# A decoder of six residual blocks over four batch places: the loop body cut at another point of the chain, and every engine's order written by another planner

## The chip, the cores and the metric

The kernel runs on one core of a Trainium2 chip. The metric is device microseconds (us) of one execution, from its first to its last instruction and what lies around it. Executions of the kernel before took 8432.12, 8434.49 and 8440.28 us; the median, 8434.49 us, is the time before. The profiled execution is a separate one.

The engines are named as in the profile: PE is TensorE (matmuls), PEld its weight loads, DVE is VectorE, ACT is ScalarE, POOL is GpSimd, SP issues the DMAs.

## The reference

Input `x` is 64 sequences of 128 tokens by 128 channels, in float32, and `ctx_1024` 64 contexts of 120 rows. Six blocks follow one another, each as `x = layernorm(x + block(x))`:

```python
x = ln(x + ssd_mixer(x))            # 4352 channels, conv of 4 taps and SiLU, 32 heads with decays, gate, projection
x = ln(x + cross_attention(x, ctx)) # 16 heads of 8, key mask
x = ln(x + moe(x))                  # top 2 of 8 experts, SiLU(g) * v, 256 wide
x = ln(x + causal_attention(x))     # 16 heads; the softmax runs over all keys, the causal mask comes after it
x = ln(x + decoder_layer(x, ctx))   # a value projection, ln, cross attention of 8 heads, ln, relu MLP of 512, ln
x = ln(x + cells(x))                # six attention cells, 8 heads, each over earlier nodes, then ln
```

Every sequence is independent of the others, and inside one sequence nearly everything is a chain: the mixer needs all of its convolution before its heads, and cell c needs the node of cell c - 1.

## The kernel before

**Tiling.** A trip of the loop handles four sequences, one in each of four places (`SLOTS = 4`, index `s`), so there are 16 trips. All weights stay in SBUF. Each place has its own part `big[:, s]` of 32 tiles of 128x128, its own `y`, `x_N` (the residual), statistics and so on. `chain()` lists the work of one place as some 120 items `(kind, what, lag)`: 9 convolution jobs `conv` (8 of four tiles of 128 channels, `conv 0` of two) with their `conv_silu`, `dt`, `z`, `cum`, then `turn_xs`, four `ssd` steps with `ssd_out`, `gated`, `mixer_out`; then the attention, expert, MLP items; then six cells (`qkv, scores, edges, turn_m, probs, pv, turn_v, turn_o, project` each), `turn_node`, `add_x5` and the last `norm` ("x6"). An item may use several engines: PE fills a PSUM bank, ACT or DVE reads it, POOL finishes. The lag says how many items back the last needed one lies.

**The mixer.** A `conv` job: PE puts four products in a bank (L720, as most matmuls, which pass through one helper), ACT writes tap 3 with bias (`conv_heads`, L1049), DVE adds three taps for each of four tiles (`conv_taps`, L1374, 12 instructions; 6 for `conv 0`), and only then the bank is free. ACT's tanh (L1060) and two POOL products (L1232, L1233) make the SiLU. An `ssd` step uses four banks: decays (ACT exponential) and B*C products, multiplied on DVE (`decay_products`, L1402, two instructions), and `ssd_out` accumulates in the one `acc` bank; so one place at a time goes through its four steps.

**The order.** The planner `schedule()` runs when the kernel is built. It places whole items, one after the other, with durations from `engine_times`. Among the items whose parts could all start within 0.3 us of the soonest (`NEAR`), it takes the one of the place with the most work left, corrected by a table `URGENCY` per kind and by `MIXER_LEAD`: until the heads of the mixer, each place is moved 30 us ahead of the next one. Parts on ACT, DVE and POOL may go into earlier gaps of those engines. Each engine's instructions are then written out in the order of the planned starts (`engine_order`), and each engine executes in that order whatever happens. PSUM: seven banks (`RING`) are handed out strictly in turn, by the order of jobs on PE (`TURN`); a job waits until the job seven before it has been read.

**The trip's ends.** `Fori(0, TRIPS)` runs on each engine. At its end every engine drains and raises `engines_done`. SP waits for the last norms of all four places, stores `y` in one DMA (L676), waits until it has landed, waits for the engines, clears the semaphores and lets the engines go (`store_and_clear`, L671 to L681). Then it loads the residual `x_N` (L684). `x_in_T` of the next trip is loaded when all four places are through the mixer, the context when all are through the keys of the second cross attention. POOL first turns the masks (L1185, L1186). PE issues nine matmuls of 512 columns (`WARM_UP`) before the first product of a trip.

Of the kernel before, what the change touches and what calls it, by code (L numbers as in the profile page):

```python
# [21 lines left out]
ALU = mybir.AluOpType  # L22
# [43 lines left out]
RESIDUAL = {name: i + 1 for i, name in enumerate(n for names in BACKGROUND.values() for n in names if n)}  # L66
# [50 lines left out]
def chain():  # L117
# [44 lines left out]
    yield from normed("x1")  # L162
    yield from attention(CROSS0)
# [24 lines left out]
def engine_times(kind, what):  # L188
# [13 lines left out]
    if kind == "causal_p":  # L202
        return ("pool", 0, 5.1),
# [21 lines left out]
    if kind == "conv":  # L225
        return ((("pe", 0, 0.43), ("act", 0.65, 0.69), ("dve", 0.9, 1.56)) if what == 0 else
                (("pe", 0, 0.87), ("act", 1.1, 1.38), ("dve", 1.6, 3.12)))
    if kind == "conv_silu":
# [10 lines left out]
        "turn_o": (("pe", 0, 0.11), ("act", 0.3, 0.16)),  # L239
        "gate": (("pe", 0, 0.05), ("dve", 0.42, 0.75)),  # L240
# [12 lines left out]
def psum_jobs(kind, what, s):  # L253
# [23 lines left out]
    elif kind == "experts_down":  # L277
# [6 lines left out]
NEAR = 0.3  # L284

MIXER_LEAD = 30.0
LEAD = 0.0
# [5 lines left out]
def schedule():  # L293

    items = list(chain())
    held_for = [engine_times(kind, what) for kind, what, _ in items]
    banks_of = [len(list(psum_jobs(kind, what, 0))) for kind, what, _ in items]
    heads_from = items.index(("ssd", 0, 2))  # L300
    on_tensor = ["pe" in {e for e, *_ in times} for times in held_for]
    cost = [sum(t for _, _, t in times) for times in held_for]
    left = [sum(cost[k:]) for k in range(len(items) + 1)]
    busy = dict(pe=[], act=[], dve=[], pool=[])
    ends = [[] for _ in range(SLOTS)]
    released = [0.0] * RING
    silus, sums = [0.0, 0.0], [0.0, 0.0]
    last = {}
    turns = 0

    def gap(engine, at, t):

        spans = busy[engine]
        if engine == "pe":
            return max(at, spans[-1][1]) if spans else at
        k = len(spans)
        while k and spans[k - 1][1] > at:
            k -= 1
        for a, b in spans[k:]:
            if at + t <= a:  # L320
                break
            at = max(at, b)
        return at

    def times(s):

        kind, what, lag = items[len(ends[s])]
        done = ends[s][:max(0, len(ends[s]) - lag + 1)]
        at = max(done) + HOP if done else 0.0
        banks = banks_of[len(ends[s])]  # L330
        out = []
        nominal = 0.0
        for engine, wait, t in held_for[len(ends[s])]:
            nominal += wait
            at += wait
            if engine == "pe":
                for k in range(banks):
                    at = max(at, released[len(released) - RING + k] - k * t / banks)
            if kind in ("conv_silu", "experts_up") and engine in ("act", "pool"):
                at = max(at, silus[-2] if engine == "act" else 0, last.get(("silu", engine), 0))  # L340
            if kind == "conv" and engine == "act":
                at = max(at, last.get(("conv", engine), 0))
            if kind == "ssd" and engine == "act":
                at = max(at, sums[-2])
            at = gap(engine.strip("~"), at, t)
            out.append((engine, at, at + t, at - nominal))
        return out

    def place(s):

        kind, what, _ = items[len(ends[s])]
        held = times(s)
        for engine, at, end, _ in held:
            busy[engine.strip("~")].append((at, end))
            if engine != "pe":
                busy[engine.strip("~")].sort()
            for name, kinds in (("silu", ("conv_silu", "experts_up")), ("conv", ("conv",))):
                if kind in kinds:
                    last[name, engine] = end
        end = max(t for e, _, t, _ in held if e[0] != "~")  # L360
        if kind == "dt":
            unread[s] = len(released)
        if kind == "z":
            released[unread.pop(s)] = end
        released.extend([end] * banks_of[len(ends[s])])
        if kind in ("conv_silu", "experts_up"):
            silus.append(next(t for e, _, t, _ in held if e == "pool"))
        if kind == "ssd_out":
            sums.append(end)
        ends[s].append(end)  # L370
        return (kind, what, s), {e.strip("~"): t for e, t, *_ in held}

    unread = {}
    while True:
        choices = []
        for s in range(SLOTS):
            while len(ends[s]) < len(items) and not on_tensor[len(ends[s])]:
                yield place(s)
                turns += items[len(ends[s]) - 1][0] == "gated"
            k = len(ends[s])  # L380
            if k < len(items) and on_tensor[k] and (items[k][:2] != ("ssd", 0) or turns == s):
                lead = MIXER_LEAD if k < heads_from else LEAD
                order = -left[k] - lead * (SLOTS - s) - URGENCY.get(items[k][0], 0)
                choices.append((max(t for *_, t in times(s)), order, s))
        if not choices:
            if all(len(e) == len(items) for e in ends):
                return
            continue
        soonest = min(choices)[0]
        yield place(min((c for c in choices if c[0] <= soonest + NEAR), key=lambda c: c[1:])[2])  # L390


PLAN = list(schedule())


def engine_order(engine):

    return [item for item, starts in sorted(PLAN, key=lambda p: p[1].get(engine, min(p[1].values())))]


def order_of(kinds, engine="pe"):

    return {item: i for i, item in enumerate(x for x in engine_order(engine) if x[0] in kinds)}


CONV, SSD = (order_of((kind,)) for kind in ("conv", "ssd"))
SILU = order_of(("conv_silu", "experts_up"), "act")
JOBS = [job for item in engine_order("pe") for job in psum_jobs(*item)]
TURN = {job: (i % RING, i // RING + 1) for i, job in enumerate(JOBS)}


def build_decoder(nc, d, out):
    slots = range(SLOTS)
    ctx = ExitStack()
    with ctx:
# [163 lines left out]
        x_loaded = sem("x_loaded")  # L579
        res_loaded = sem("res_loaded")  # L580
        ctx_loaded = sem("ctx_loaded")
        stored = sem("stored")
        go = {e: sem("go_" + e) for e in ("pe", "act", "dve", "pool")}

        dve_step = sem("dve_step")
# [30 lines left out]
        def arrived(eng, job):  # L616

            b, n = TURN[job]
            eng.wait_ge(bank_full[b], n)
            return bank[b]  # L620
# [1040 lines left out]
```

## Time and profile before

| | |
|---|---|
| median of three | 8434.49 us |
| the profiled execution | 8439.32 us |
| its span | 8437.5 us, mean granted TensorE clock 0.872 |
| instructions | 193258 |
| PE, DVE, ACT, POOL busy | 77%, 60%, 50%, 38% of the span |
| DMA queues | 44.60 MB over the span, 5 GB/s |

A busy share is the union of the time in which the engine had an instruction. The granted clock is 1.00 at 2.4 GHz and 0.50 at 1.2 GHz. "idle before <- X" is idle time of an engine ended by X. A row of a timeline merges neighbouring instructions of one kind.

### The profile page before, as it was taken

The numbers are of one execution on the slowest core, as the hardware profiler recorded it, in microseconds if no ns is written. First come the engines' busy times: TensorE is split into PE (matmuls) and PEld (weight loads), VectorE is DVE, ScalarE is ACT, GpSimd is POOL, SyncE is SP. The second block draws the span as 40 slices with busy tenths as digits, with TensorE's granted clock in tenths as the row PEclk, the third lists the DMA queues.
The fourth block names the chain that finished last, engine by engine and source line by source line (L and its number), as shares of the span: only waits on it lengthen the run. The fifth ranks groups of instructions, "written<-read, shape, count | busy, mean of one in ns | idle before, by whom it ended". The sixth has DMA issues, their size and how long they took to land. (4 is left out here: it accounts for less than half of the span.)

```text
span 8437.5 us, 193258 instructions
## 1 busy us (share of the span) xinstructions
PE 6470.4 (77%) x74984; PEld 5178.1 (61%) x74984; DVE 5027.1 (60%) x16662; ACT 4248.6 (50%) x12048; POOL 3221.2 (38%) x3944
## 2 busy tenths in 40 slices
PE   5877868788687786868868688687887768777687
PEld 4656656566565665656656566565665656656566
DVE  6547475474754747557475574755647556475564
ACT  4355453544535545454554545545455454454544
POOL 4415244152441524415254252442524425144351
PEclk8988978889798997989979899787998989889898
DMA  1000000000000000000000000000000000000000
GB/s 70 4 4 3 3 4 4 4 3 3 4 4 4 3 3 4 4 4 3 3 5 3 4 3 3 5 3 4 3 3 5 3 4 3 3 5 3 4 2 3
DMA packets 22397, 44.60 MB, mean 5 GB/s; under 512 B 5672, under 2 KB 16304, under 8 KB 20784
## 3 DMA queue, kind: packets, MB, share of 16 engines
q1 hardware_dynamic: 21424, 31.27, 1.2%
q8 instruction: 654, 10.72, 0.5%
q14 instruction: 319, 2.61, 0.1%
HBM read 27.07 MB, written 4.19 MB: 4 GB/s over the span
## 5 line engine op out<-in xcount | busy, mean ns | idle before, releaser
L720 PE MATMUL bank<-big 32*128 32x120 f32 (+6 forms) x20006 | 1592.5, 347 | 398.4 <-POOL big L1233 222.8
L1374 DVE SCALAR_TENSOR_TENSOR big<-bank,cols,big 128x127 f32<-128x127 f32 (+2 forms) x6144 | 1604.1, 342 | 388.3 <-ACT big L1049 388.2
L1197 POOL TENSOR_SCALAR rstd<-mv 128x1 f32<-128x1 f32 x640 | 151.6, 237 | 3855.0 <-DVE mv L1557 2193.0
L720 PEld LDWEIGHTS bank<-big 32*128 32x128 f32 (+3 forms) x20006 | 1043.2, 199 | 716.7 <-issue 454.9
L1461 DVE TENSOR_REDUCE top_score<-bank 128x2 f32<-128x256 f32 (+3 forms) x2304 | 939.1, 471 | 700.2 <-PE bank L720 698.0
L1232 POOL TENSOR_TENSOR tanh_v<-tanh_v,big 128x512 f32<-128x512 f32 x768 | 978.9, 1275 | 394.3 <-ACT tanh_v L1060 380.4
L720 PE MATMUL bank<-x_in_T,in_w 128*128 128x128 f32 x4608 | 810.6, 336 | 261.8 <-DVE big L1374 241.4
L1233 POOL TENSOR_TENSOR big<-tanh_v,big 128x512 f32<-128x512 f32 x768 | 974.3, 1269 | 60.2
L1049 ACT ACTIVATE big<-bank,cols 128x128 f32<-128x128 f32 x2048 | 766.1, 475 | 453.3 <-PE bank L720 452.9
L720 PEld LDWEIGHTS bank<-x_in_T,in_w 128*128 128x128 f32 x4608 | 717.7, 239 | 337.5 <-DVE big L1374 269.8
L1130 ACT ACTIVATE big<-bank 128x256 f32<-128x256 f32 (+2 forms) x2048 | 675.1, 416 | 405.9 <-PE bank L720 405.3
L720 PE MATMUL bank<-big,cell_w 128*128 128x128 f32 x3840 | 672.9, 301 | 65.5 <-ACT big L1139 30.0
L720 PE MATMUL bank<-top_T,shape_c 32*128 32x128 f32 (+1 forms) x11264 | 636.2, 286 | 0.0
L1467 DVE RECIPROCAL inv<-bank 128x8 f32<-128x8 f32 (+1 forms) x576 | 123.6, 215 | 842.4 <-PE bank L948 841.6
L720 PEld LDWEIGHTS bank<-big,cell_w 128*128 128x128 f32 x3840 | 516.7, 195 | 174.1 <-issue 54.2
L720 PEld LDWEIGHTS bank<-top_T,shape_c 32*128 32x128 f32 (+1 forms) x11264 | 563.2, 190 | 42.6 <-issue 23.3
L720 PE MATMUL bank<-big,up_w 128*128 128x128 f32 x4096 | 492.9, 277 | 43.2 <-DVE big L1506 43.2
L720 PEld LDWEIGHTS bank<-big,up_w 128*128 128x128 f32 x4096 | 469.8, 192 | 58.5 <-DVE big L1506 58.5
L720 PE MATMUL bank<-causal_h,ident_h 128*128 128x512 bf16 x656 | 285.5, 471 | 256.4 <-issue 185.8
L1111 ACT ACTIVATE big<-bank,cell_bias 128x128 f32<-128x128 f32 x1152 | 339.7, 369 | 265.3 <-PE bank L720 265.3
L1506 DVE SCALAR_TENSOR_TENSOR big<-bank,cols,big 128x128 f32<-128x128 f32 x1024 | 287.7, 343 | 286.7 <-POOL big L1233 286.7
L720 PE MATMUL bank<-big,head_values 128*17 128x128 f32 (+2 forms) x11264 | 423.2, 277 | 28.9 <-POOL big L1223 17.4
(172 smaller groups left out, 11204.8 us busy)
## 6 DMA issues: line engine op xcount, KB each, us to landing
x_in_T<-in_x_T SPq DMA_DIRECT2D x16, 256.0 KB, 2.6
big<-in_prep SPq DMA_DIRECT2D x1, 4096.0 KB
x_N<-in_x SPq DMA_DIRECT2D x16, 256.0 KB, 3.5
out_x<-y SPq DMA_DIRECT2D x16, 256.0 KB, 2.3
ctx_T<-in_ctx_T SPq DMA_DIRECT2D x16, 240.0 KB, 2.5
in_w<-in_w_in SPq DMA_DIRECT2D x1, 2320.0 KB
up_w<-in_up SPq DMA_DIRECT2D x1, 2048.0 KB
misc_w<-in_misc SPq DMA_DIRECT2D x1, 1860.0 KB
```

The costliest lines, as they stand in the source:

```text
L720: return pe.matmul(o, lhsT, rhs, start=start, stop=stop, skip_group_check=True)
L1049: ins = act.activation(v[:, t, :], b[:, t * P:(t + 1) * P], ACT.Identity, scale=col("taps", TAPS * ch + TAPS - 1), bias=col("conv_b", ch))
L1111: act.activation(dst, b[:, i * TOK:(i + 1) * TOK], ACT.Identity, bias=cell_bias[:, i, a.cell:a.cell + 1])
L1130: ins = act.activation(to, sc, ACT.Exp, scale=what.scale)
L1197: link(pool.tensor_scalar(rstd[:, s, 0:1], mv[:, s, 1:2], 1e-6 if name == "node" else 1e-5, None, ALU.add))
L1232: link(pool.tensor_tensor(th, th, u, ALU.mult))
L1233: pool.tensor_tensor(u, th, u, ALU.add).then_inc(silu_done, 1)
L1374: ins = dve.scalar_tensor_tensor(out=v[:, t, back:], in0=b[:, t * P:(t + 1) * P - back], scalar=col("taps", TAPS * ch + TAPS - 1 - back), ...
L1461: read_out(dve.tensor_reduce(tops(s, a, j), b, AX, ALU.max), job)
L1467: link(dve.reciprocal(inv[:, s, 0:a.heads], both[:, :, a.dh]))
L1506: ins = dve.scalar_tensor_tensor(out=ht, in0=b[:, t * P:(t + 1) * P], scalar=col("e2", 4 * what + t), in1=ht, op0=ALU.add, op1=ALU.mult)
```

## The change

1. **Where the body is cut.** The chain of each place is cut ahead of `qkv` of the sixth cell (`SPLIT`, the same for all four places). A loop body holds the older sequence's part from there on (sixth cell, `turn_node`, `add_x5`, norm "x6") and, behind it, the newer sequence's part up to the fifth cell's `project`. Three bodies are written out: FILL (newer only), STEADY (15 times in the loop), DRAIN (older only). In `needs`, a newer item needs all older items of its own place, and nothing of other places. On ACT the first newer item of a place waits for its norm "x6"; DVE's `mixer_out` waits for the place's residual and store.
2. **The planner.** It places one engine's part of an item at a time: always the part that can start soonest; among equal starts, the one whose item has the longest path (with times and lags) to the end of the body. `URGENCY` is empty; `NEAR`, `MIXER_LEAD` and the filling of earlier gaps are gone. PE keeps the chain's order inside a place. A `conv` is two DVE parts of two tiles (6 instructions each; `conv 0` remains one part), a `causal_p` four POOL parts, and other items may go between them. The order of the places in the heads is free (`ssd_rank`).
3. **PSUM banks.** A job takes the bank that is free soonest, not the next in turn. A job of four banks starts only when four are given back.
4. **Transfers per place.** `x_in_T`, context and masks, residual and output are loaded and stored for each place, with a semaphore each: at the start of a body those of `x_in_T` and of the context for the next sequences (16 DMAs), the residual after the statistics of "x6", the store after its norm. At a body's end SP waits for all of them and for the engines, clears and lets go. The masks are turned by POOL per place, in an item `mask` after the norm "x1".
5. The nine warm-up matmuls are in FILL alone.

```diff
+SPLIT = [INDEX[at] for at in (("qkv", CELLS[5]), ("qkv", CELLS[5]), ("qkv", CELLS[5]), ("qkv", CELLS[5]))]
+def is_new(item, s):
+    return INDEX[item] < SPLIT[s]
...
-HOP = 0.2
-NEAR = 0.3
-MIXER_LEAD = 30.0
-URGENCY = dict(ssd=-30, turn_xs=-100, gate=30, experts_up=-100, turn_comb=400, ssd_out=-400,
-               lin2=30, pv=-400, edges=100, lin1=400, qkv=-30, probs=-30, dt=30, experts_down=-30)
+URGENCY = dict()
...
+    for s, items in enumerate(sequences):
+        new = [is_new(item[:2], s) for item in items]
+        first_new = new.index(True) if True in new else len(items)
+        needs.append([range(max(first_new if new[k] else 0, k - items[k][2] + 1)) for k in range(len(items))])
+        length = [0.0] * (len(items) + 1)
+        for k in range(len(items) - 1, -1, -1):
+            at, end = 0.0, 0.0
+            for engine, wait, t in parts[s][k]:
+                at += wait
+                end = end if engine[0] == "~" else max(end, at + t)
+            length[k] = end + HOP + max([length[j] for j in range(k + 1, min(len(items), k + 13)) if k in needs[s][j]], default=0)
+        path.append(length)
...
+        if engine == "pe":
+            if any(end[s][j] is None and not began[s][j] and parts[s][j][0][0] == "pe" for j in range(k)):
+                return None
+            if (kind, what) == ("ssd", 0) and (in_ssd is not None or padded[len(gated_end)] != s):
+                return None
...
+            free = sorted(b for b in bank_free if b is not None)
+            if len(free) < banks_of[s][k]:
+                return None
+            for j in range(banks_of[s][k]):
+                at = max(at, free[j] - j * t / banks_of[s][k])
...
+                    choices.append((at, -path[s][k] - URGENCY.get(items[k][0], 0), s, k, engine))
...
+        at, _, s, k, engine = min(choices)
...
+        self.sequences = [(ITEMS[SPLIT[s]:] if older else []) + (ITEMS[:SPLIT[s]] if newer else []) for s in range(SLOTS)]
...
+FILL, STEADY, DRAIN = Body(False, True), Body(True, True), Body(True, False)
...
+            def end_body(body):
+                for s in slots:
+                    if body.newer:
+                        sync.wait_ge(x_loaded[s], 16)
+                        sync.wait_ge(ctx_loaded[s], 48)
+                        sync.wait_ge(res_loaded[s], 16)
+                    if body.older:
+                        sync.wait_ge(stored[s], 16)
+                sync.wait_ge(engines_done, 4)
+                sync.sem_clear(trip_sems)
+                for name in go:
+                    sync.sem_inc(go[name], 1)
...
-                for _ in range(WARM_UP if job == JOBS[0] else 0):
+                    for _ in range(WARM_UP if body is FILL and job == body.jobs[0] else 0):
...
+                    if body.older and is_new(here[0], s) and s not in started:
+                        act.wait_ge(x_norm[s], body.norm_count(s, "x6"))
+                        started.add(s)
...
+            emit(FILL)
+            with act.Fori(0, TRIPS - 1):
+                emit(STEADY)
+            emit(DRAIN)
...
+                    if kind == "mask":
+                        if is_new(here[0], s):
+                            pool.wait_ge(ctx_loaded[s], 48)
+                            pool.wait_ge(y_stats[s], body.stats_count(s, "x1"))
                         pool.tensor_copy(key_mask[s], mask_u8[:, s, :]).then_inc(mask_turned[s], 1)
+                        pool.tensor_scalar(key_off[:, s, :], mask_u8[:, s, :], -1.0, None, ALU.add).then_inc(mask_ready[s], 1)
...
-                    tiles = conv_tiles(c)
+                    tiles = list(enumerate(conv_tiles(c)))[2 * part:2 * part + 2]
...
-                        dve.wait_ge(res_loaded, 16)
+                        dve.wait_ge(res_loaded[s], 16)
+                        if body.older:
+                            dve.wait_ge(stored[s], 16)
```

## Rows read from the trace of the kernel before

**Rows 1.** The page: busy us, share of the span and instructions of each engine.
```profile
PE 6470.4 (77%) x74984; PEld 5178.1 (61%) x74984; DVE 5027.1 (60%) x16662; ACT 4248.6 (50%) x12048; POOL 3221.2 (38%) x3944
```
**Rows 2.** The output tile: its stores, ns min/median/max, first and last start us.
```profile
L676 SPq DMA_DIRECT2D out_x<-y x16: 400/412/425, 577.2 to 8434.1; - x16
```
**Rows 3.** Windows of a middle trip: us, then busy of each engine, granted clock, DMA.
```profile
3695.00:3719.80 24.80, 9.01 (x75) 5.36 (x73) 10.89 (x38) 3.83 (x14) 6.31 (x16) 0.65 0.00 1
3719.80:3732.60 12.80, 3.98 (x10) 1.46 (x11) 0.00 (x0) 1.28 (x1) 1.63 (x2) 0.50 0.17 47
3735.40:3798.30 62.90, 31.61 (x164) 26.41 (x163) 54.61 (x213) 47.60 (x114) 35.15 (x33) 0.67 0.00 1
3798.30:3893.00 94.70, 79.91 (x861) 61.56 (x861) 83.67 (x272) 53.87 (x125) 61.75 (x60) 0.91 0.01 1
3893.00:4103.00 210.00, 168.81 (x2025) 140.01 (x2026) 120.00 (x373) 84.91 (x244) 96.12 (x136) 0.91 0.02 4
4103.00:4212.80 109.80, 99.21 (x1475) 78.56 (x1471) 42.36 (x135) 70.03 (x243) 0.00 (x0) 1.00 0.01 2
```
**Rows 4.** Timeline over a trip's end: start, duration us, instruction, idle before it.
```profile
3705.26 1.41 DVE L1461 TENSOR_REDUCE top_score<-bank 128x2 f32<-128x256 f32 x4
3706.82 0.45 PE L907 MATMUL bank<-shape_c,top_score 128*128 128x128 f32 x1 [7.85 <-DVE top_score L1461]
3714.85 0.35 DVE L1487 SCALAR_TENSOR_TENSOR big<-bank,rows,big 128x128 f32<-128x128 f32 x1 [1.86 <-PE bank L720]
3719.29 0.35 DVE L1331 TENSOR_SCALAR y<-y,mv,rstd 128x128 f32<-128x128 f32 x1 [0.99 <-POOL rstd L1199]
3719.79 0.41 SPq L676 DMA_DIRECT2D out_x<-y  x1
...
3723.11 0.34 SPq L684 DMA_DIRECT2D x_N<-in_x  x1
...
3726.32 1.46 PE L720 MATMUL bank<-causal_h,ident_h 128*128 128x512 bf16 x3 [10.52 <-issue]
3730.08 2.72 PE L720 MATMUL bank<-causal_h,ident_h 128*128 128x512 bf16 x6 [2.30 <-issue]
3732.59 1.22 PE L720 MATMUL bank<-x_in_T,in_w 128*128 128x128 f32 x8
3735.39 3.17 DVE L1374 SCALAR_TENSOR_TENSOR big<-bank,cols,big 128x127 f32<-128x127 f32 x12 [15.75 <-ACT big L1049]
```
**Rows 5.** Windows of L1374 alone (convolution taps), then of L1402 alone.
```profile
3735.40:3798.30 62.90, 52.60 (x203) 0.67 0.00 1
3798.30:3873.00 74.70, 53.98 (x207) 0.91 0.01 1
...
3798.30:3893.00 94.70, 20.52 (x32) 0.91 0.01 1
```
**Rows 6.** Timeline of the mixer: a two-tile conv on DVE; heads on PE.
```profile
3756.62 1.63 DVE L1374 SCALAR_TENSOR_TENSOR xs_T<-bank,cols,xs_T 128x127 f32<-128x127 f32 x6
...
3798.38 1.87 PE L720 MATMUL bank<-big 64*128 64x128 f32 x14 [5.13 <-POOL big L1233]
...
3886.15 0.39 PE L720 MATMUL bank<-causal_h,ident_h 128*128 128x512 bf16 x1
...
3889.25 1.16 PE L720 MATMUL bank<-big,misc_w 128*128 128x128 f32 x8
```
**Rows 7.** Waits of PE, 3793 to 3893, then 3893 to 4103: us, times, longest.
```profile
PE bank L720 <- POOL big L1233: 13.9, 4, 5.1
...
PE bank L975 <- DVE comb L1520: 8.4, 2, 7.1
```
**Rows 8.** Windows of L1487 alone (a cell's last instruction), cells and trip's end.
```profile
4103.00:4213.00 110.00, 6.42 (x19) 1.00 0.01 2
3689.00:3720.00 31.00, 1.66 (x5) 0.71 0.01 2
```

More of the change, by code:

```diff
@@ L283 @@
 HOP = 0.2
-NEAR = 0.3
-MIXER_LEAD = 30.0
-LEAD = 0.0
-URGENCY = dict(ssd=-30, turn_xs=-100, gate=30, experts_up=-100, turn_comb=400, ssd_out=-400,
-               lin2=30, pv=-400, edges=100, lin1=400, qkv=-30, probs=-30, dt=30, experts_down=-30)
[L293 to L313, printed above, removed]
-        if engine == "pe":
[L315 to L373, printed above, removed]
@@ L374, in schedule @@
     while True:
         choices = []
[L376 to L384, printed above, removed]
@@ L406 @@
[L406 to L409, printed above, removed]
+        for s, items in enumerate(sequences):
+            waiting = [k for k in range(len(items)) if end[s][k] is None][:14]
+            for k in waiting:
+                at = ready(s, k)
+                if at is not None:
+                    engine = parts[s][k][len(began[s][k])][0].strip("~")
+                    choices.append((at, -path[s][k] - URGENCY.get(items[k][0], 0), s, k, engine))
@@ new lines, in schedule @@
+        if (kind, what) == ("ssd", 0) and engine == "pe":
+            in_ssd = s
+        if len(began[s][k]) < len(parts[s][k]):
+            continue
+        end[s][k] = max(a + t for a, (e, _, t) in zip(began[s][k], parts[s][k]) if e[0] != "~")
+        if kind == "dt":
+            held["z", s] = held.pop((s, k))
+        free = held.pop((s, k), []) + (held.pop(("z", s)) if kind == "z" else [])
+        last = parts[s][k][-1][2] if parts[s][k][-1][0][0] != "~" else 0.0
+        for j, b in enumerate(free):
+            bank_free[b] = end[s][k] - (len(free) - 1 - j) * last / len(free)
@@ L818, in ssd_outputs @@
                     ins.then_inc(ssd_read, 1)
[L820 removed]
+                for kind, what, s, part in body.turns["pe"]:
+                    here[0] = (kind, what)
                     if kind in ("edges", "qkv", "scores", "turn_m", "probs", "pv", "turn_v", "turn_o", "project"):
@@ L1165, in _ @@
                 end_trip(act, "act")
+            emit(FILL)
+            with act.Fori(0, TRIPS - 1):
+                emit(STEADY)
+            emit(DRAIN)
         @block.gpsimd
@@ L1238, in _ @@
                 end_trip(pool, "pool")
+            emit(FILL)
+            with pool.Fori(0, TRIPS - 1):
+                emit(STEADY)
+            emit(DRAIN)
         @block.vector
@@ L1561, in _ @@
                 end_trip(dve, "dve")
+            emit(FILL)
+            with dve.Fori(0, TRIPS - 1):
+                emit(STEADY)
+            emit(DRAIN)
 def _host_layout(a):
```

389 lines of the change are left out of this document (257 added, 132 removed).

## The prediction, made before the kernel was run

> **What bounds the kernel now.** I read the page's busy shares first. PE leads with 77%, and no engine is full [rows 1]. The stores come 523.8 us apart (577.2 to 8434.1 us in 15 intervals) [rows 2], so the kernel is 16 equal trips, and one trip has to be understood. The windows of a middle trip [rows 3] show four stretches with different limits:
>
> - 3735 to 3798 us: only convolution. DVE is busy 54.6 of 62.9 us, PE half, at a granted clock of 0.67. DVE bounds.
> - 3798 to 3893 us: the heads run beside the second half of the convolution. DVE 83.7 of 94.7 us, PE 79.9: both near full.
> - 3893 to 4103 us: attention, experts, decoder layer. PE 168.8 of 210 us, the others about half or less. PE bounds, with 41 us of holes that come from chains of four places only.
> - 4103 to 4213 us: cells. PE 99.2 of 109.8 us at full clock.
>
> Then the end of a trip, seen one trip earlier: from 3695.0 to 3719.8 us PE is busy 9.0 us at a clock of 0.65, and from 3719.8 to 3732.6 us it does nothing but warm-up. The timeline [rows 4] tells why. One place is a cell behind the other three. Its scores lie ready, but DVE has the three other places' last norms, each with a round trip to POOL, ahead of them in its order: the reduction comes at 3705.26, and PE has stood for 7.85 us. Then this place goes through its cell alone, at the low clock, until 3719.6. The store must land, SP clears, and PE's first instruction comes 3.2 us after SP's next DMA (3723.11 to 3726.32), with another stop of 2.30 us after three matmuls. First product 3732.59, first tap on DVE 3735.39. So 40.4 us of each trip (3695.0 to 3735.4) hold little.
>
> **The change part by part.** I count the change of one trip's time, then the first and the last body.
>
> *The trip's end, removed:* 40.4 us. Work inside it that stays: PE's 9.0 us were mostly at half clock, so about 5 us at full clock, 5.5 us at the cell stage's share (99.2/109.8) [rows 3].
>
> *The new body end, added.* It lies between the fifth and the sixth cell. (a) The last place's fifth cell drains. The lone place shows the upper end: 3706.82 to 3715.2, 8.4 us at half clock [rows 4]. The lower end is 0. The planner gives equal starts to the place with the longest path, which keeps places in step, so others fill most of it: 3 us. (b) SP clears and lets go. The gap of 3.3 us from store to next issue contains the store's landing; the store is no longer last in a body, so I estimate 1 us (0 to 3.3). (c) PE's restart, 3.2 + 2.3 = 5.5 us, stays: it depends on no data. (d) PE comes back at the low clock without warm-up: its first few us of work take twice as long, 3 us (0 to 5). Sum 12.5 us.
>
> The row's restart of 5.5 us comes with a DMA share of 0.17 where the work itself moves almost nothing [rows 3]. The Trainium skill ("Runtime: NRT & Kernel Launch", section on instruction fetch mechanics) says that a taken branch whose target is out of the fetched pages stalls the engine on a fetch. That speaks against hopes for a free body end: STEADY still branches back 14 times, and by the rule and by the row alike the 5.5 us stay; without such a stall the sum would be 5.5 us per trip lower.
>
> *Sixth cell to convolution.* A place's convolution must wait for its own norm "x6". From the cell's last DVE instruction to the end of that norm it is 3714.85 to 3719.64, 4.8 us; from the first product to the first tap 2.8 us (3732.59 to 3735.39) [rows 4]. The other places' cells cover about 4 us of these 7.6: 3.6 us exposed (0 to 7.6).
>
> Sum of the ends: -40.4 + 5.5 + 12.5 + 3.6 = -18.8 us per trip.
>
> *The mixer.* Here the new priority costs something. Convolution items have a longer path than any `ssd` item of any place, the 30 us lead between places is gone, and an `ssd` step needs four free banks while waiting convolutions take each bank as it comes. So I expect the four places to go through the convolution in step, and the heads to start when about three jobs are left. Before, half of the taps (207 of 410) ran beside the heads [rows 5]. DVE's work: a tile pair costs 1.63 us [rows 6], a job of four tiles in two parts 3.26 against 3.17 in one [rows 4]. 32 x 3.26 + 4 x 1.63 = 110.8 us. DVE's other mixer work is 54.6 + 83.7 - 52.6 - 54.0 - 20.5 = 11.2 us, half of it (dt, cumulative sums) before the heads: 5.6. Less three jobs, 9.8: the heads start 106.6 us after the first tap, against 62.9 now. Then 16 steps. With PE undisturbed a step takes 3889.25 - 3886.15 = 3.1 us [rows 6], 49.6 us, and I allow 2 us at each of three changes of place: 55.6. Now the heads take 94.7 us, 5.9 a step, because DVE is full and PE waits for POOL (13.9 us in four waits [rows 7]). New mixer 162.2 us against 157.6: +4.6. Bounds: 3.1 to 5.9 us a step, so 0 to +45 us (below nothing only if places do spread, -10 us).
>
> *Middle and cells.* PE's holes there, 41.2 us in 210, could shrink by banks out of turn or grow, since the order of 120 items changes throughout. No row shows the new order. Bounds -20 us (half the holes) to +20 us (as many again); I take 0, because the one wait there that is large, 7.1 us for the gates' result [rows 7], is a chain that all places enter together, and the new priority keeps them together too. The sixth cell costs what a cell costs now, 109.8 us for 19 to 20 of its last instructions [rows 8], 22 us for four places.
>
> *At nothing:* the transfers per place. 16 DMAs at a body's start take SP some 16 x 0.4 us (length of the rows of SP [rows 4]), and the sixth cell's 22 us cover them; what is queued behind them on SP is only the residual and store after "x6". Without that cover PE would wait some 7 us for `x_in_T` of the last place. The waits of `mixer_out` on DVE for residual and store come 160 us after these are issued; if they were late, all of DVE's later taps would stand. The ACT wait for "x6" has the other places' cell work queued behind it, but the plan itself puts newer items behind "x6". The masks, three small POOL instructions a place, lie in a stretch where POOL is busy 96 of 210 us [rows 3].
>
> Period: 523.8 - 18.8 + 4.6 = 509.6 us.
>
> *First and last body.* The first tap of the first trip is at 577.2 - 523.8 + (3735.4 - 3719.8) = 69.0 us. FILL lacks a body end, a sixth cell and its link to the convolution: 509.6 - 12.5 - 22 - 3.6 = 471.5. Fifteen bodies: 7644. DRAIN: 12.5 + 22 + 4.8 and 3 for the store: 42. Sum 8226.5 us of span; the profiled execution lies 1.8 us above its span and 4.8 above the median, so 8224 us in terms of the median.
>
> **The rivals.**
>
> *Better order (A).* The planner also fills the middle. For it: 41 us of PE holes in 210, and 14.8 in the heads. Against: the chains and POOL's work are as long as before. At 17 us a trip it gives 8224 - 16 x 17 = 7950 us.
>
> *Heads behind the convolution (B), the slower side.* Place: the mixer. If a step doesn't reach 3.1 us because four of seven banks, the exponential and the DVE products bind it, or because heads that start all late leave PE idle first, the loss passes the gain. It decides at a mixer of 157.6 + 18.8 = 176.4 us, that is at (176.4 - 106.6 - 6)/16 = 4.0 us a step. At 4.6 us the mixer takes 186.2, the trip 533.6, the kernel 8224 + 16 x 24.0 = 8608 us; at today's 5.9 us some 8940. For it: no row shows four steps on end at 3.1 us. Against: the two that are undisturbed do it.
>
> *The straggler comes back (C).* The planner's durations are nominal; if one place is again a cell behind at the new cut, 12 to 15 us of the gain are gone, and the trip is about where it was: 8440 us.
>
> **How the numbers follow.** My forecast 0.42 (own range 8130 to 8330), A 0.20, B 0.27, C 0.11. The range for 8 in 10 goes into A and B: 7940 to 8580. A difference under 0.2% can't be told from no change here. Faster: 0.42 + 0.20 + 0.03 of C = 0.65. Same 0.07, of C and the near side of B. Slower 0.28.
>
> **What would show it.** In the windows of a steady body: PE's hole at the body's end about 10 us instead of 38; a DVE-bound stretch with PE half idle of about 105 us instead of 63; behind it heads with PE over 0.9 busy and little of L1374's successor among them; the middle at 210 us with PE about 0.80. The forecast is wrong if taps and heads overlap as before (then it is too high by 10 to 40 us a trip less what DVE gives up), if a step of the heads takes over 4 us, or if the middle's PE share moves by more than 0.05.

## The result, and the profile after

The changed kernel takes 8686.44 us (median of three, 8685.85 to 8696.54) against 8434.49 us: a ratio of 1.0301, 95% interval 1.0278 to 1.0324. It is 3.0% slower, where 8224 us, 2.5% faster, was forecast.

The page of the changed kernel, its first lines (span; busy us, share, instructions; busy tenths in 40 slices):

```profile
span 8684.1 us, 193810 instructions
PE 6578.6 (76%) x74849; PEld 5339.0 (61%) x74849; DVE 5004.2 (58%) x16662; ACT 4245.3 (49%) x12033; POOL 3217.4 (37%) x4040
PEclk7987869889698887988978788787887878878788
q1 hardware_dynamic: 56320, 31.29, 1.2%
```

Nothing here says where 250 us went. PE has the same matmuls (less the 135 of the warm-up in 15 trips) and is busy 108 us longer than in [rows 1], at a lower mean clock (0.832 against 0.872); DVE and POOL have the same work. The page can't answer, since its shares average over stages. So I cut one steady body of each kernel at instructions that both have: the last cell instruction before the body's end, the first tap on DVE, the last `ring_l` product of the heads. The windows of the changed kernel between such points (columns as in [rows 3]):

```profile
3799.70:3837.60 37.90, 29.62 (x342) 25.18 (x342) 15.95 (x58) 15.47 (x53) 6.24 (x16) 0.91 0.11 25
3837.60:3890.00 52.40, 27.18 (x124) 23.67 (x124) 45.39 (x178) 44.86 (x109) 28.81 (x29) 0.63 0.02 6
3890.00:3922.00 32.00, 18.33 (x70) 15.63 (x71) 30.74 (x121) 13.67 (x38) 2.60 (x4) 0.50 0.00 1
3922.00:3956.70 34.70, 15.81 (x78) 12.59 (x76) 34.35 (x128) 19.43 (x48) 30.47 (x25) 0.60 0.00 0
3956.70:3971.80 15.10, 0.01 (x2) 0.04 (x2) 0.00 (x0) 3.51 (x7) 14.63 (x13) 0.50 0.00 0
3971.80:4027.80 56.00, 54.72 (x707) 39.37 (x708) 26.89 (x52) 22.67 (x40) 18.78 (x23) 0.95 0.01 2
4027.80:4337.80 310.00, 263.30 (x3355) 216.01 (x3352) 158.24 (x505) 145.65 (x463) 99.30 (x145) 0.92 0.01 2
```

The row to look at is the fifth: for 15.1 us neither PE nor DVE does anything, and POOL is busy 14.6 of them. The third points to its cause: for 32 us POOL, which is so badly missed later, has 2.6 us of work. The timeline of the changed kernel (start, duration, instruction, idle before) shows both ends of this and the body's end:

```profile
3798.93 0.79 DVE L1624 SCALAR_TENSOR_TENSOR big<-bank,rows,big 128x128 f32<-128x128 f32 x2 [0.23 <-PE bank L794]
3800.80 0.35 SPq L718 DMA_DIRECT2D x_in_T<-in_x_T  x1
...
3803.90 1.65 PE L794 MATMUL bank<-big,cell_w 128*128 128x128 f32 x6 [4.57 <-issue]
...
3837.59 4.71 DVE L1508 SCALAR_TENSOR_TENSOR big<-bank,cols,big 128x127 f32<-128x127 f32 x18 [0.22 <-ACT big L1159]
...
3892.09 0.72 POOL L1354 TENSOR_TENSOR xs_T<-tanh_v,xs_T 128x256 f32<-128x256 f32 x1
...
3895.55 15.46 DVE L1508 SCALAR_TENSOR_TENSOR big<-bank,cols,big 128x127 f32<-128x127 f32 x60 [0.63 <-ACT big L1159]
...
3921.44 1.16 ACT L1170 ACTIVATE tanh_v<-big 128x512 f32<-128x512 f32 x2
...
3922.16 1.27 POOL L1353 TENSOR_TENSOR tanh_v<-tanh_v,big 128x512 f32<-128x512 f32 x1 [29.35 <-ACT tanh_v L1170]
...
3927.02 0.28 DVE L1521 COPY cum_sum<-bank 96x128 f32<-96x128 f32 x1
...
3931.95 24.68 DVE L1508 SCALAR_TENSOR_TENSOR big<-bank,cols,big 128x127 f32<-128x127 f32 x96
...
3970.38 1.26 POOL L1354 TENSOR_TENSOR big<-tanh_v,big 128x512 f32<-128x512 f32 x1
...
3971.79 1.62 PE L794 MATMUL bank<-big 64*128 64x128 f32 x11 [22.86 <-POOL big L1354]
...
3973.87 1.29 DVE L1536 TENSOR_TENSOR ring_l<-bank,ring_l 128x512 f32<-128x512 f32 x2 [17.24 <-PE bank L794]
```

Read downwards: DVE does 60 taps in one piece at 3895.6, and as many after 3911. POOL has no SiLU to do from 3892.8 to 3922.2. The cumulative sums (`cum`) of the places come on DVE at 3927.0, behind 312 of the 408 taps of the four places; 96 are left. From about there on POOL has one SiLU after the other, the last tap passes at 3956.6, and PE waits 22.86 us for a SiLU before it multiplies the first B and C. The kernel itself doesn't let a SiLU wait for the sums: the tanh at 3921.44 runs 5.6 us ahead of them. It stands so late because the planner placed it behind them, and ACT executes in the planned order. In the kernel before, the same wait was 5.1 us at the first heads, and the heads then ran beside the taps [rows 6, 7].

In one table, each kernel's steady trip in three pieces (us, from the timelines; the trip is their sum):

| kernel | cells' end to first tap | first tap to last heads product | from there to the cells' end | trip | median us |
|---|---|---|---|---|---|
| before | (with the third) | 154.7 | 369.1 | 523.8 | 8434 |
| changed | 37.9 | 190.2 | 310.0 | 538.1 | 8686 |

Before, the last product of the heads in this trip ended at 3890.1. The 523.8 us are the mean distance of the stores, and 369.1 us is what is left of it beside this trip's mixer. So the cut and everything around it brought 369.1 - 347.9 = 21.2 us a trip, and the mixer lost 35.5. The trips differ by a few us: over all 15 intervals from first tap to first tap the mean is 538.6 us against 523.7. That makes some 224 of the 247 us by which the span grew; the rest lies outside these intervals, most of it behind the first tap of the last trip (535 us to the end against 514).

### The profile page after: what moved, and what is told of

Same layout as the page of the kernel before. It is cut to its first block and busy times, and to the rows that moved or that the text cites. A ratio compares the mean times of both kernels' runs of the same rounds, so it can differ in the third digit from the quotient of the medians.

```text
span 8684.1 us, 193810 instructions
## 1 busy us (share of the span) xinstructions
PE 6578.6 (76%) x74849; PEld 5339.0 (61%) x74849; DVE 5004.2 (58%) x16662; ACT 4245.3 (49%) x12033; POOL 3217.4 (37%) x4040
## 2 busy tenths in 40 slices
DMA packets 57277, 44.37 MB, mean 5 GB/s; under 512 B 30328, under 2 KB 55296, under 8 KB 55680
## 5 line engine op out<-in xcount | busy, mean ns | idle before, releaser
L794 PE MATMUL bank<-big 32*128 32x120 f32 (+6 forms) x20006 | 1511.2, 346 | 631.7 <-POOL big L1354 365.9
L794 PEld LDWEIGHTS bank<-big 32*128 32x128 f32 (+3 forms) x20006 | 991.8, 194 | 915.1 <-issue 604.9
L794 PE MATMUL bank<-x_in_T,in_w 128*128 128x128 f32 x4608 | 964.9, 383 | 578.4 <-DVE big L1508 563.2
L794 PEld LDWEIGHTS bank<-x_in_T,in_w 128*128 128x128 f32 x4608 | 856.5, 281 | 676.2 <-DVE big L1508 652.8
L794 PE MATMUL bank<-big,cell_w 128*128 128x128 f32 x3840 | 711.2, 311 | 71.3 <-issue 65.7
L1536 DVE TENSOR_TENSOR ring_l<-bank,ring_l 128x512 f32<-128x512 f32 x512 | 330.0, 686 | 698.8 <-PE bank L794 698.8
L794 PEld LDWEIGHTS bank<-big,cell_w 128*128 128x128 f32 x3840 | 560.2, 209 | 162.7 <-issue 100.0
L794 PE MATMUL bank<-top_T,shape_c 32*128 32x128 f32 (+1 forms) x11264 | 605.2, 290 | 0.0
L1170 ACT ACTIVATE tanh_v<-big 128x512 f32<-128x512 f32 x512 | 323.8, 639 | 501.0 <-POOL big L1354 500.5
L1200 ACT ACTIVATE ring_l<-bank 128x512 f32<-128x512 f32 x512 | 302.0, 595 | 406.6 <-PE bank L794 391.7
```

What stands on the lines that cost most here:

```text
L794: return pe.matmul(o, lhsT, rhs, start=start, stop=stop, skip_group_check=True)
L1170: act.activation(tanh_v[:, i % 2, 0:n * P].rearrange("p (t c) -> p t c", t=n), v, ACT.Tanh).then_inc(tanh_done, 1)
L1200: read_out(act.activation(ring_l[:, 2 * (u % 2) + odd, :], b[:], ACT.Exp), job)
L1536: read_out(dve.tensor_tensor(m, b[:], m, ALU.mult), ("bc", t, s, odd))
```

## The experiments

The theory S after this profile: the planner measures urgency by the length of a chain of items, as if each engine were free for it. `cum` needs only DVE's 1.0 us, but by the lags in `chain()` the plan lets every SiLU from job 3 on start only behind it. The plan sets convolution jobs 3 to 6 of all four places ahead of `cum` on DVE, and 120 taps pass while POOL waits; POOL, which needs some 94 us in the mixer, stands for 29 us and is then the bound. The rival T: the heads are late because DVE's taps and the four free banks bind, and POOL is only busy beside them.

**The sums first.** One entry in the table of the changed kernel.

```diff
-URGENCY = dict()
+URGENCY = {'cum': 100}
```

> The changed kernel with one entry in the planner's table: URGENCY = {'cum': 100}, so that the cumulative sums of a place go ahead of other places' convolution taps on DVE. Theory S (the sums gate the SiLUs): in the changed kernel the SiLUs from job 3 on stand behind the sums in the chain, the sums stand behind some 20 jobs of taps on DVE, POOL idles 29 us and then has a backlog that holds the heads back until 14 us after the last tap. With the sums first the 29 us hole of POOL is gone, the heads start about 110 us after the first tap instead of 133, and the trip loses 18 to 23 us: 8320 to 8400 us. Rival T (taps bind anyway): DVE's taps and the four free banks decide when the heads start; POOL's hole only moves. Then at most 5 us a trip go: 8600 to 8690 us.

Measured: 8416.61 us, ratio to before 0.9982 (0.9972 to 0.9991): 270 us less than the changed kernel, 16 us a trip. The trip's pieces are 38.0, 173.4 and 310.8 us. All of the gain lies in the mixer. Its time misses the expected 8320 to 8400 by 17 us: one hole of POOL shrank where it was expected to go, and PE still waits 10.48 us for a SiLU ahead of the heads. Timeline of POOL and DVE in this run:

```profile
3740.64 0.73 POOL L1357 TENSOR_TENSOR xs_T<-xs_T,z_silu 128x256 f32<-128x256 f32 x1 [22.68 <-ACT xs_T L1150]
...
3782.62 0.73 POOL L1353 TENSOR_TENSOR tanh_v<-tanh_v,xs_T 128x256 f32<-128x256 f32 x1 [14.96 <-ACT tanh_v L1170]
...
3829.62 4.28 DVE L1508 SCALAR_TENSOR_TENSOR big<-bank,cols,big 128x126 f32<-128x126 f32 x16
3838.38 1.29 DVE L1536 TENSOR_TENSOR ring_l<-bank,ring_l 128x512 f32<-128x512 f32 x2 [4.47 <-PE bank L794]
...
3890.69 1.29 DVE L1536 TENSOR_TENSOR ring_l<-bank,ring_l 128x512 f32<-128x512 f32 x2 [1.81 <-PE bank L794]
```

The hole of 29.35 us is now one of 14.96, DVE's pause between taps and heads 4.47 us instead of some 17. T is refuted for these 16 us a trip: a single weight on a 1 us item moved them, with the same taps and the same rule for the banks, and the two other pieces of the trip stayed (37.9 and 310.0 before the edit). For what is left it isn't: the heads' first product on PE now comes 117.7 us after the first tap, 2.4 us behind the last one. The first hole, 22.7 us ahead of the `z` products, is there as before.

**Half of POOL's SiLU left out.** All orders as in the changed kernel. This kernel leaves out the product of tanh and input, so its output is not the reference's; it serves for the time alone.

```diff
-                        link(pool.tensor_tensor(th, th, u, ALU.mult))
+                        if kind == "experts_up":
+                            link(pool.tensor_tensor(th, th, u, ALU.mult))
```

> The changed kernel, all orders as in it, with POOL's first product of each convolution SiLU left out (L1353 for conv_silu; the product of tanh and input is missing in the output). POOL's work per SiLU falls from 2.56 to 1.27 us. Theory S (POOL's backlog after its 29 us hole holds the heads back): POOL catches up with DVE before the last tap, the heads start 3 to 6 us after it instead of 15, so 10 to 12 us a trip go: 8490 to 8530 us. Rival U (the heads start late because of the taps and the four free banks, POOL only happens to be busy): within 40 us of 8686 us.

Measured: 8363.5 us, 323 us under the changed kernel, 19.3 us a trip by the landmarks (518.8 us), all in the mixer (170.5 us, the others 37.9 and 310.5). Rival U (within 40 us of 8686) is refuted. S had the side right and the size too small, 8490 to 8530 us: I had put the heads 3 to 6 us after the last tap, and they come without a pause. DVE in this run:

```profile
3805.71 4.68 DVE L1509 SCALAR_TENSOR_TENSOR big<-bank,cols,big 128x127 f32<-128x127 f32 x18
3811.35 1.29 DVE L1537 TENSOR_TENSOR ring_l<-bank,ring_l 128x512 f32<-128x512 f32 x2 [0.96 <-PE bank L794]
```

The first heads product comes 117.1 us after the first tap (3694.3) instead of 136.3. With DVE's order untouched, POOL's speed moved the start of the heads by 19.2 us. That is the second half of S, and it also shows the limit of the order: even without POOL's backlog the places are in step, PE's first heads product comes 115.0 us after the first tap where the last tap ends at 116.1, and no heads product of DVE runs beside a tap.

**Banks strictly in turn.** The planner takes the next bank, and a job waits for it.

```diff
-            free = sorted(b for b in bank_free if b is not None)
-            if len(free) < banks_of[s][k]:
+            free = [bank_free[(turn_at[0] + j) % RING] for j in range(banks_of[s][k])]
+            if None in free:
                 return None
...
+            held[s, k] = [(turn_at[0] + j) % RING for j in range(banks_of[s][k])]
+            turn_at[0] += banks_of[s][k]
```

> The changed kernel with the seven PSUM banks handed out strictly in turn again, in the planner and so in the kernel; all else as changed. Theory: free choice of banks is not what made the kernel slower; with the banks in turn the heads come a little earlier, because waiting convolutions can't take every bank, but other jobs wait more; 8650 to 8800 us. Rival (bank starvation: a step of the heads needs four free banks and the convolutions take each one): in turn the step gets its place in the row, taps and heads overlap, at least 15 us a trip go: under 8450 us.

Measured: 8532.37 us, neither as expected: 154 us faster than the changed kernel, yet far from the rival's 8450. Pieces 37.4, 179.0, 312.8. The middle isn't slower with banks in turn beyond 2.8 us, so free choice of banks was worth almost nothing behind the mixer; in the mixer it cost 11 us. The first heads product comes 124.6 us after the first tap, right at the last tap, so the rival's picture (overlap of taps and heads) isn't what happened. The trace fits S: with the banks in turn the sums of two places come 54.1 us after the first tap (3772.9), where all four came after 89.4 us in the changed kernel, and POOL's hole of 29.35 us is one of 9.12 and one of 5.59.

```profile
3827.08 0.28 DVE L1522 COPY cum_sum<-bank 96x128 f32<-96x128 f32 x1
...
3857.91 0.29 DVE L1522 COPY cum_sum<-bank 96x128 f32<-96x128 f32 x1
```

No run holds the sums fixed and changes the banks alone, so how much of the 11 us comes this way isn't shown.

**The old planner without its weights.**

```diff
-MIXER_LEAD = 30.0
-URGENCY = dict(ssd=-30, turn_xs=-100, gate=30, ...)
+MIXER_LEAD = 0.0
+URGENCY = dict()
```

> The kernel before with its old planner, but an empty URGENCY table and MIXER_LEAD = 0: the places are no longer set 30 us apart in the mixer and no kind is preferred. Theory (the ordering weights carried the old time): it becomes slower by 10 to 20 us a trip, 8600 to 8750 us, the same size as the loss of the change. Rival (the weights are worth little, the loss is the new planner's own): within 60 us of 8434 us.

Measured: 8494.08 us, ratio 1.0076 (1.0059 to 1.0093). The theory's 8600 to 8750 us is refuted, and the time stands at the very edge of the rival's band (60 us around 8434): in the old planner weights and lead together were worth 60 us, a quarter of the loss. Their absence alone doesn't make the 250 us.

**The cut after the cells.**

```diff
-SPLIT = [... ("qkv", CELLS[5]) four times]
+SPLIT = [... ("turn_node", None) four times]
```

> The changed kernel with the body cut ahead of turn_node instead of ahead of the sixth cell, for all four places: at a body's end stand all six cells, and only the last norms are left to the next body. Theory (the place of the cut is worth what other places' cells cover): the restart of PE now stands alone with the norms and the first products, so the trip gains 2 to 6 us: 8710 to 8790 us. Rival (the cut at the sixth cell is what saves the trip's end, 19 us a trip in the prediction's sum): 8950 us or more. Second rival (its place is indifferent): 8670 to 8700 us.

Measured: 8696.65 us, the second rival: indifferent. Pieces 13.9, 189.2, 336.2; ends and rest together 350.1 us against 347.9 with the cut ahead of the sixth cell. What the new body end saves, it saves at both places. Why isn't separated; by code and trace no place comes a cell late, no store is waited for, and PE starts on real work. Having the sixth cell behind the body's end gives about 1 us a trip as long as all places are in step.

**Heads beside taps.** On top of the sums first.

```diff
+            if kind == "conv" and <convolution jobs that hold a bank> >= 3:   # <...>: in words
+                return None
...
-choices.append((at, -path[s][k] - URGENCY.get(items[k][0], 0), s, k, engine))
+choices.append((at, -path[s][k] - URGENCY.get(items[k][0], 0)
+                - (30 * (SLOTS - s) if <item is new and ahead of ("ssd", 0)> else 0), s, k, engine))
```

> The kernel of the run with the sums first, and two more edits in the planner: at most three convolution jobs hold a bank at a time, so that four are left for a step of the heads, and items ahead of the heads get a lead of 30 us per place. Theory (the places in step and the banks keep taps and heads apart): the first heads start 70 to 80 us after the first tap, the mixer falls from 173 to about 160 us, DVE bounding it, and the kernel comes to 8200 to 8350 us. Rival (PE bounds behind the mixer, what the mixer gives back is waited for later): 8380 to 8430 us, as with the sums first alone.

Measured: 8428.65 us, as with the sums first (8416.61). That lies in the rival's band, but not for its reason: the rival let the mixer get shorter and lose it again behind, and the mixer got no shorter. Theory half right and its price wrong: the first heads product does come 72 us after the first tap, but the last comes at 171.7 (173.4 without the edits). Windows of this run, up to the last tap and behind it:

```profile
3730.80:3856.70 125.90, 71.26 (x416) 58.36 (x416) 114.88 (x431) 87.64 (x209) 89.22 (x78) 0.65 0.01 3
3856.70:3902.50 45.80, 44.06 (x559) 31.80 (x560) 23.01 (x47) 16.01 (x28) 6.77 (x14) 0.92 0.01 2
```

Beside the taps only four of the sixteen steps ran: one place's. Twelve steps are left and take 45.8 us, with PE full. DVE has the same 138 us of work and now lies idle 11 us among the taps. An early start of the first heads is no measure of overlap; what is left after the last tap is.

**A planner with the trace's durations and weights searched over.** At most two convolution jobs with a bank, the lead of 30 us, durations as the trace shows them, and weights found by trying many in the planner. The limit and the lead are written as in the run before, with 2 in place of 3.

```diff
-URGENCY = dict()
+URGENCY = {'cum': 100, 'probs': -10, 'causal_p': 10, 'experts_up': 30, 'gated': -30, 'ssd': 300, 'norm': 10}
...
-        "z": (("act", 0, 0.95), ("pool", 0.95, 1.48)),
+        "z": (("act", 0, 2.3), ("pool", 2.4, 1.48)),
...
-                (("pe", 0, 0.87), ("act", 1.1, 1.38), ("dve", 1.0, 1.75), ("dve", 1.75, 1.75)))
+                (("pe", 0, 0.9), ("act", 1.1, 1.5), ("dve", 1.2, 1.65), ("dve", 1.65, 1.65)))
...
-        return ("act", 0, 0.52), ("pool", 0.7, 1.5 if what == 0 else 2.55)
+        return ("act", 0, 0.64), ("pool", 0.75, 1.5 if what == 0 else 2.6)
```

> As the run with overlap, but at most two convolution jobs with a bank, durations of z, convolution and SiLU in the planner as the trace shows them (z 2.3 us on ACT, taps 1.65 us a part, tanh 0.64 us, SiLU 2.6 us), and weights for seven kinds: ssd 300, cum 100, experts_up 30, causal_p 10, norm 10, probs -10, gated -30. Theory (a planner with honest durations and heads ahead of taps makes the new body pay): heads from 50 us after the first tap on, places spread, mixer about 150 us or less exposed, holes of PE behind it partly filled; 7800 to 8100 us. Rival (order in the middle can't be bought, only the mixer's part): 8200 to 8300 us.

Measured: 7796.59 us, ratio to before 0.9243 (0.9227 to 0.9258). It beats both kernels: 638 us under the one before and 890 under the changed one, with the same instructions on PE, DVE and POOL. The theory's band began at 7800 us; the mixer, expected at 150 us or less, takes 158.4. Its windows from first tap to last heads product, and from there to the cells' end:

```profile
3451.40:3609.80 158.40, 112.51 (x1018) 89.12 (x1017) 141.65 (x488) 103.01 (x238) 98.93 (x98) 0.77 0.01 4
3609.80:3898.80 289.00, 252.90 (x3342) 209.74 (x3340) 158.92 (x501) 145.75 (x462) 98.51 (x144) 0.95 0.01 2
```

Against the last window of the changed kernel, PE's busy share there is 0.875 instead of 0.849 and its clock 0.95 instead of 0.92; PE's 263.3 busy us became 252.9 with about the same matmuls. Pieces: 33.8, 158.4, 289.0.

In the mixer the gain can be counted in steps of the heads. The windows of the `ring_l` products alone (L1539, two to a step) up to the last tap and behind it:

```profile
3451.40:3579.00 127.60, 10.20 (x16) 0.75 0.01 4
3579.00:3609.80 30.80, 10.28 (x16) 0.88 0.01 2
```

Eight of the sixteen steps run beside the taps, and 30.8 us are left behind the last tap. In the kernel before it was twelve steps, with 17.3 us left; in the changed kernel none, with 71.2 us left.

Four runs take this apart. The table repeats the pieces of all, each from one trip; over 15 trips the means lie up to 3 us from them (522.6 for the heads beside taps):

| run | cells' end to first tap | mixer | rest | trip | median us |
|---|---|---|---|---|---|
| sums first | 38.0 | 173.4 | 310.8 | 522.2 | 8416.6 |
| heads beside taps | 39.2 | 171.7 | 314.7 | 525.7 | 8428.7 |
| searched | 33.8 | 158.4 | 289.0 | 481.3 | 7796.6 |
| limit, lead, durations, cum 100 only | 37.9 | 167.3 | 310.2 | 515.4 | 8307.7 |
| searched, without cum 100 | 34.5 | 167.9 | 313.0 | 515.4 | 8288.6 |
| changed kernel with the searched weights alone | 36.2 | 172.8 | 296.1 | 505.2 | 8122.1 |
| searched, cut after the cells | 13.7 | 165.4 | 312.6 | 491.6 | 7917.5 |

**Limit, lead and durations without the weights:**

> The searched kernel with its table of weights cut down to cum 100 (limit of two convolution jobs, lead, and durations as in it). It tells what limit, lead and durations give without the weights. Theory (the weights, above all ssd 300, bring heads beside the taps and fill the middle): most of the gain goes, 8250 to 8420 us. Rival (banks and durations did it): 7800 to 7950 us.

8307.68 us, in the expected band. The rest of the trip is at 310.2 us, as in the changed kernel: without the weights these edits touch the mixer alone.

**The searched kernel without its weight for the sums:**

> The searched kernel without its weight cum 100. Theory S (the sums gate the SiLUs wherever convolutions crowd DVE): POOL again has holes of 10 us and more, the mixer is longer, the trip 10 to 16 us slower: 7950 to 8060 us. Rival (with two convolution jobs at a time and places 30 us apart DVE no longer crowds the sums out): within 50 us of 7797 us.

8288.64 us: 492 us slower than the searched kernel, about twice to three times what S expected. Only 9.5 us a trip of it lie in the mixer, where POOL waits for ACT's tanh 29.8 us against 23.8; 24 us lie behind it, which S doesn't explain. All orders of the greedy planner change with one weight, and the seven weights were found together. This run can't be read as the price of `cum`.

**The weights alone:**

> The changed kernel with the searched table of weights alone (no limit on convolution jobs, no lead, durations as in the change). Theory (weights can't help the heads while convolutions take every bank): heads start only 110 us or more after the first tap as with the sums first, the middle gains some 10 us a trip from the weights: 8220 to 8350 us. Rival (weights are enough): under 8000 us.

8122.1 us, 100 us better than the band. The heads come 118.4 us after the first tap, as expected, and the mixer is as with the sums first (172.8). The middle gained 14 us, the cells' end 2. The two halves don't add up: against the sums first, limit, lead and durations bring 109 us, the weights 295, and both together 620.

**The searched kernel cut after the cells:**

> The searched kernel cut ahead of turn_node instead of the sixth cell. In the changed kernel the place of the cut was worth 1.1 us a trip (8697 against 8686 us). Theory (with places spread by the lead, sixth cells of late places run beside the first convolutions of early ones, so the cut pays here): 10 to 20 us a trip slower, 7950 to 8120 us. Rival (the cut's place is worth next to nothing here too): 7780 to 7850 us.

7917.45 us, 121 us slower: 10.3 us by the pieces of this trip, 8 us a trip over all 15. The rival (7780 to 7850) is refuted, and the time lies 33 us under the theory's band. The theory's reason isn't shown either. Cells' end and rest together differ by 3.5 us (326.3 against 322.8), 7.0 us lie in the mixer, and there the order is another one: four steps run beside the taps instead of eight (`ring_l` alone, as above).

```profile
3514.30:3634.20 119.90, 5.14 (x8) 0.68 0.02 5
3634.20:3679.70 45.50, 15.36 (x24) 0.91 0.01 2
```

The weights were found for the cut ahead of the sixth cell. As with the run before last, one edit gives another plan throughout, so these 8 us can't be read as the price of the cut alone.

## Why the prediction was wrong, step by step

- **The start of the heads: the step that failed.** "The heads start 106.6 us after the first tap"; measured 134.2 (3837.6 to 3971.8), 27.6 us later. The sum took DVE's work alone, 110.8 + 5.6 us, and let the heads start when three jobs (9.8 us) were left. Both parts of it were wrong. First, POOL's work, 96.9 of 157.6 us in the same stage before, wasn't in the sum, and nothing asked who gives POOL its work when the order changes. 110.8 us of taps hide 94 us of POOL only if POOL isn't left idle for more than 17 us; it was idle 22.7 and 29.4. With half of the SiLU left out PE's first heads product comes at 115.0 instead of 134.2 us: 19.2 us are POOL's. Second, the other 8.4 us are the three jobs: in no run of the new planner without a lead did the heads come before the convolution was all but done. The 27.6 us are nearly the whole miss of the period: 509.6 + 27.6 = 537.2 against 538.1 us. With the sums first (8416.6 us) the start comes after 117.7 us, and the same sum is off by 11.1.
- **The trip's end.** Predicted -18.8 us; measured, between the same two landmarks, 347.9 - 369.1 = -21.2. (The mixer came out at +35.5 us where +4.6 was forecast. Of these 30.9 us, 27.6 are the start of the heads, 0.4 the steps, and 2.9 a matter of borders: the forecast's 157.6 us for the old mixer end at 3893.0, 2.9 us behind its last heads product.) The total is better than its parts. SP's clearing was estimated at 1 us; it issues 1.1 us after the last cell instruction ends (3799.72 to 3800.80). PE starts 3.1 us later, against 3.2. The second stop of 2.30 us, counted as staying, doesn't appear.
- **Sixth cell to convolution.** Predicted 12.5 + 22 + 3.6 = 38.1, measured 37.9 from the last cell instruction to the first tap. That they agree is in part luck: 3 of the 38.1 us belong to the drain ahead of that instruction, 2.3 to the stop that didn't come, and from PE's restart to the first tap it took 33.7 us (3803.90 to 3837.59) where 28.6 had been counted.
- **Places in step.** As forecast, and more so: 119.0 us from the first tap to the last (3837.6 to 3956.6), where about 105 had been named as the sign, and not one `ring_l` product among them.
- **A step of the heads.** Predicted 55.6 us for sixteen with the changes of place; measured 56.0 (3971.8 to 4027.8). Rival B had put its price here, 4.0 us a step and more. It was 3.5. B named the right side and the right stage, and one of its two conditions, heads that start all late and leave PE idle first, is near to what happened; but it priced the loss by the step and named no POOL. Its example, a mixer of 186.2 us and 8608 us, is close to 190.2 and 8686 by luck.
- **Middle and cells at nothing.** 309.3 us predicted (471.5 less 162.2), 310.0 measured, with a border 2.9 us earlier. The new order and free banks changed little there, and the runs with other weights (289.0 to 314.7) show that the bounds of 20 us were about right.
- **First and last body.** With 538.1 us a trip the same formula gives 69.0 + 500.2 + 15 x 538.1 + 42 = 8683 us, the span is 8684.1.
- **At nothing: transfers and masks.** 57277 DMA packets instead of 22397, and no wait of PE for a DMA from 3799 to 4338 us. The cover by the sixth cell was worth something: with the cut after the cells PE waits for `x_in_T`, 3.1 us in two waits in the body whose pieces stand above, where the prediction had some 7 us without cover. The half jobs of taps were counted with 110.8 us, 4.2 more than the 52.6 + 54.0 us of [rows 5], and cost nothing: 60 taps took 15.46 us, 0.258 each, against 3.17/12 = 0.264 in one row of twelve [rows 4].
- **The range and the signs.** The range ended at 8580 us because its slow case was built from a step of the heads. A bound for their start (POOL's 94 us after its holes) was missing. So was a sign for it: none of the three signs of a wrong forecast came (overlap as before, a step over 4 us, another PE share in the middle), and the forecast was wrong all the same.

## What to carry to other kernels

When an order is rewritten, sum the work of every engine in the stage that changes, not only of the one that is full, and ask for each what its next piece of work waits for: an engine at 61% of its stage became the bound here once it was left idle early. A priority by longest path doesn't know that a 1 us item feeds a scarce engine; look for small items that many others wait for, and give them a weight. Overlap is worth what it takes away behind the last instruction of the first stage. Take a planner's durations from the trace before you search over its weights; what the durations alone bring was not measured here.

## What the runs showed that I had not expected

A restart at a loop's end cost PE 4.57 us between real matmuls and had no second stop. In the kernel before, with matmuls of 512 columns first, one of 2.30 us followed; it comes in all 15 of its restarts, with 1.35 to 2.30 us, so the prediction had read off the longest. The Trainium skill ("Runtime: NRT & Kernel Launch", section "Instruction fetch mechanics") says that a taken branch to a target outside the fetched pages stalls the engine on a fetch. The traces fit it so far as PE's first matmul comes 3.1 and 3.2 us after SP's next DMA in the two kernels; that this is a fetch, or the second stop one, no run here shows.

PE's clock in the changed kernel's convolution is at 0.50 for whole windows (3890 to 3922 us), with PE busy 18.3 of 32 us: all of its busy time there is slow time. With more such stretches PE's busy sum is larger (6578.6 against 6470.4 us for the same work, mean clock 0.832 against 0.872), so a larger busy sum isn't more work.

Left open: how much of the 11 us that banks in turn gained in the mixer comes from earlier sums, which of the seven weights fills the middle, what the limit, the lead and the durations bring each for itself, and why the place of the cut costs more in the searched kernel.
